# Softmax attention in phases over all four blocks, with the products by keys of the last two key blocks packed

## What was changed

The layer no longer loops over blocks. First all 16 token tiles are normalised, transposed, projected and roped; then the 32 groups of all blocks (NG) run as one sequence of slots; the output projection of the first 12 token tiles is done in the last slot, that of the last 4 behind it. The bias of q, k and v is added by a product with ones on TensorE instead of by VectorE, and ScalarE instead of VectorE reads v. The products by keys have 11 units a group (KEY_UNITS) instead of 16: those of the third key block go two to a bank, those of the fourth four to a bank, with one mask product and one exponential for each bank. The stacking, the output transposes and the normalisation have other places in a slot.

```diff
+    KEY_UNITS = [(0, h, 1) for h in range(HG)] + [(1, h, 1) for h in range(HG)] + [(2, 0, 2), (2, 2, 2), (3, 0, HG)]
+    KEY_AT, KEYS_TO = [0, 1, 2, 3, 4, 5, 6, 7, 8, 10, 12], [4, 8, 10, 11]
+    NK = len(KEY_UNITS)
     NPB, NSB = 3, 3
-
-    STACK_AT, SCORE_STEPS, NEG_AT, OUT_AT, LAST_AT = [8, 10], 12, 14, 5, 1
+    NT = NB * BT
+    NG = NB * NHG
+
+    STACK_AT, READ_Q_AT, READ_K_AT = [3, 11], 4, 14
+    LAST_AT, OUT_AT, NORMALISE_AT = 1, 7, 10
+    SCORE_STEPS, NEG_AT = 12, 14
     STACK_FIRST = [4, 11]
-    ROOT_AT, NORM_AT = 5, 9
-    READ_Q_AT = 9
-    READ_K_AT, NORMALISE_AT = 14, 8
...
+        def slots(engine, slot):
+
+
+            for G in range(3):
+                slot(G, G % 2)
+            with engine.Fori(0, (NG - 6) // 2) as t:
                 for p in range(2):
+                    slot(2 * t + p + 3, 1 - p)
+            for G in range(NG - 3, NG):
+                slot(G, G % 2)
...
+        def y_bank(n):
+
+            return p_ps[n % 2] if n >= NT - BT else s_ps[2]
...
+            def qkv(b, i):
...
+                for k in range(KD):
+                    nc.tensor.matmul(p_ps[n % NPB][:, :], x[:, k, i * P:(i + 1) * P], w[:, k, 0:2 * D],
+                                     start=(k == 0), stop=False)
+                nc.tensor.matmul(p_ps[n % NPB][:, :], ones[:, :], bias_rows[:, 0:2 * D], start=False, stop=True)\
+                    .then_inc(qk_ps, 1)
...
+                nc.tensor.matmul(bank, ones[:, :], bias_rows[:, 2 * D:3 * D], start=False, stop=True).then_inc(v_ps, 1)
...
+            def keys(G, par, u):
+
+                kj, h0, nh = KEY_UNITS[u]
                 N = S - kj * P
+                bank = p_ps[u % NPB][:, 0:nh * N].rearrange("p (h n) -> p h n", h=nh)
...
+                if u >= NPB:
+                    pe.wait_ge(exped, G * NK + u - NPB + 1)
+                elif not at(G, 0):
+                    pe.wait_ge(exped, G * NK)
+                for h in range(nh):
+                    nc.tensor.matmul(bank[:, h, :], kz[:, par, h0 + h, kj * P:(kj + 1) * P], qn[:, par, kj * P:S],
+                                     start=(h == 0), stop=False, skip_group_check=True)
+                nc.tensor.matmul(bank[:, :, 0:P], identb[:, :], maskb[:, :].unsqueeze(1).to_broadcast([P, nh, P]),
+                                 start=False, stop=True, skip_group_check=True).then_inc(by_keys, 1)
...
+            def slot(G, par):
+                first, last = at(G, 0), at(G, NG - 1)
+                stacking = not last and not at(G, NG - 2)
                 for u in range(NU):
+                    if not last:
+                        for a in range(-(-NU * u // SCORE_STEPS), min(NU, -(-NU * (u + 1) // SCORE_STEPS))):
+                            score(G + 1, 1 - par, a)
+                    if u in KEY_AT:
+                        keys(G, par, KEY_AT.index(u))
+                    if u == LAST_AT and not first:
+                        weigh(G - 1, 1 - par, BT - 1)
+                    if u == OUT_AT and not first:
+                        out_tokens(G - 1)
+                    if stacking and u in STACK_AT:
+                        stack(G + 2, par, STACK_AT.index(u))
+                    if u % HG == HG - 1 and u > HG:
+                        weigh(G, par, u // HG - 1)
+                    if u == NEG_AT and not last:
+                        neg(G + 1, 1 - par)
+                    if last and 2 <= u < NT - BT + 3:
+                        if u < NT - BT + 2:
+                            features(u - 2)
+                        if u > 2:
+                            project_out(u - 3)
+
+            transpose_x(0)
+            for n in range(NT):
+                qkv(n // BT, n % BT)
+                if n % BT == 1 and n // BT + 1 < NB:
+                    transpose_x(n // BT + 1)
...
+            stack(0, 0, 0)
+            stack(0, 0, 1)
+            for u in range(NU):
+                score(0, 0, u)
+                if u in STACK_FIRST:
+                    stack(1, 1, STACK_FIRST.index(u))
+            neg(0, 0)
+            pe.wait_ge(k_stacked, 2)
+            slots(pe, slot)
+            weigh(NG - 1, (NG - 1) % 2, BT - 1)
+            out_tokens(NG - 1)
+            features(NT - BT)
+            for n in range(NT - BT, NT):
+                if n + 1 < NT:
+                    features(n + 1)
+                project_out(n)
+                if n == NT - BT:
+                    transpose_x(NB)
...
+            def exps(G, u):
+
+                kj, h0, nh = KEY_UNITS[u]
+                N = S - kj * P
+                act.wait_ge(by_keys, G * NK + u + 1)
+                if h0 == 0 and (kj >= 2 or not at(G, 0)):
+                    act.wait_ge(weighted, BT * G + kj - 1)
+                nc.scalar.activation(ex[:, kj % 2, h0:h0 + nh, 0:N],
+                                     p_ps[u % NPB][:, 0:nh * N].rearrange("p (h n) -> p h n", h=nh), ACT.Exp)\
+                    .then_inc(exped, 1)
```

More of the change, by code:

```diff
@@ L1730, in softmax_attention, with at, k_bank, x_banks @@
         block = ctx.enter_context(nc.Block())
-        def groups(engine, slot, b):
-            slot(b, 0, 0)
-            with engine.Fori(0, NHG // 2 - 2) as t:
+        def slots(engine, slot):
+            for G in range(3):
+                slot(G, G % 2)
+            with engine.Fori(0, (NG - 6) // 2) as t:
                 for p in range(2):
[L1738 to L1763, removed]
+                    slot(2 * t + p + 3, 1 - p)
+            for G in range(NG - 3, NG):
+                slot(G, G % 2)
+        def at(G, n):
+            return isinstance(G, int) and G == n
+        def k_bank(G):
+            return p_ps[1] if at(G, 0) or at(G, 1) else t_ps
+        def x_banks(b):
+            return (p_ps[2], s_ps[2]) if b == NB else (o_ps, t_ps)
+        def y_bank(n):
+            return p_ps[n % 2] if n >= NT - BT else s_ps[2]
+        def split(compute, engine, G, par):
+            if not (isinstance(G, int) and G < 2):
                 engine.wait_ge(neg_psum, G - 1)
-            if at(g, 1):
+            if at(G, 1):
                 engine.wait_ge(stacked, G)
@@ L1768, in split @@
             highs, low = [(0, 1), (0, 2)], [2, 1]
-            srcs = [qkr[:, :, s, ds(g * HG * BD, HG * BD)].rearrange("p t (h d) -> p t h d", h=HG)
-                    for s in range(2)]
+            srcs = [qkr[:, s, :, ds(G, 1), :].rearrange("p t a (h d) -> p (t a) h d", h=HG) for s in range(2)]
             for s in range(2):
@@ L1801, in place_k @@
-            def place_k(b, g, par):
-                G = b * NHG + g
+                    sp.dma_start(qz[rows, par, h, :].bitcast(F32), qs[rows, par, :].bitcast(F32))\
+                        .then_inc(q_placed[par], 16)
+            def place_k(G, par):
                 sp.wait_ge(k_stacked, G + 1)
-                if not (isinstance(g, int) and g < 2):
-                    sp.wait_ge(by_keys, NU * (G - 1))
+                if not (isinstance(G, int) and G < 2):
+                    sp.wait_ge(by_keys, NK * (G - 1))
@@ L1807, in place_k @@
                 for h in range(HG):
                     rows = slice(h * 32, (h + 1) * 32)
[L1809 to L1818, removed]
@@ L1820, in _ @@
-            blocks(sp, lambda: None, body, lambda: None)
+                    sp.dma_start(kz[rows, par, h, :].bitcast(F32), ks[rows, par, :].bitcast(F32))\
+                        .then_inc(k_placed[par], 16)
+            for G in range(2):
+                place_q(G, G)
+                place_k(G, G)
+            with sp.Fori(0, NG // 2 - 1) as t:
+                for p in range(2):
+                    place_q(2 * t + p + 2, p)
+                    place_k(2 * t + p + 2, p)
         @block.tensor
@@ L1823, in _, with transpose_x @@
         def _(pe):
-            def stack(b, g, par, s):
-                G = b * NHG + g
-                bank = k_bank(g) if s == 1 else t_ps
+            def transpose_x(b):
+                pe.wait_ge(normalised, b + 1)
+                if b > 0:
+                    pe.wait_ge(xT_done, b)
+                if b == NB:
+                    pe.wait_ge(added, NT - BT)
+                for k in range(KD):
+                    for i in range(BT):
+                        last = nc.tensor.transpose(x_banks(b)[k][:, i * P:(i + 1) * P], c.xn[:, i, k * P:(k + 1) * P],
+                                                   c.ident[:, :])
+                last.then_inc(xT_ps, 1)
@@ new lines, in qkv @@
+            def qkv(b, i):
+                n = b * BT + i
+                if i == 0:
+                    pe.wait_ge(xT_done, b + 1)
+                if n == 0:
+                    pe.wait_ge(w_loaded, 16)
+                    pe.wait_ge(bias_set, 1)
+                if n >= NPB:
+                    pe.wait_ge(rope_a, n - NPB + 1)
+                x = xT[b % 2]
+                for k in range(KD):
+                    nc.tensor.matmul(p_ps[n % NPB][:, :], x[:, k, i * P:(i + 1) * P], w[:, k, 0:2 * D],
+                                     start=(k == 0), stop=False)
```

(283 more changed lines are left out.)

294 lines of the change are left out of this document (89 added, 205 removed).

## What the kernel has to compute

```python
x = x + _L0_attn_a_ref(_layernorm(x), ...)
x = x + _L0_ffn_ref(_layernorm(x), ...)
x = x + _L0_attn_b_ref(_layernorm(x), ...)
x = x + _L0_ffn_ref(_layernorm(x), ...)

def _L0_attn_b_ref(hidden_states, Wq, bq, Wk, bk, Wv, bv, Wo, bo):
    q = split_heads(hidden_states @ Wq.T + bq)
    k = split_heads(hidden_states @ Wk.T + bk)
    v = split_heads(hidden_states @ Wv.T + bv)
    q, k = apply_rope(...)           # twice, by position and by frame
    scores = jnp.einsum('bhqd,bhkd->bhqk', q, k) / math.sqrt(dh)
    scores = jnp.where(causal[None, None], scores, -jnp.inf)
    weights = jax.nn.softmax(scores, axis=-1)
    out = jnp.einsum('bhqk,bhkd->bhqd', weights, v)
    return out.transpose(0, 2, 1, 3).reshape(B, T, H * dh) @ Wo.T + bo
```

## Where the time went without the edit

| what | value |
|---|---|
| median of 3 runs | 2160.41 us (2160.15 to 2163.9) |
| the profiled execution, time | 2168.39 us |
| the profiled execution, span | 2166.6 us |
| mean granted TensorE clock, share of full speed | 0.951 |
| TensorE matmuls busy | 1956.8 us (90%) |
| VectorE busy | 1314.2 us (61%) |
| ScalarE busy | 870.7 us (40%) |
| GpSimd busy | 301.8 us (14%) |

### Profiler output for the unedited kernel

One profiled execution on the slowest core, in us unless ns is written; L12 is line 12 of the kernel. 1 busy time (PEld: TensorE's weight loads), 2 busy tenths in 40 slices (PEclk: granted clock), 3 DMA queues, 4 the chain that ended last, 5 costly groups with the idle time before them and its releaser, 6 DMA issues. The chain is left out here.

```text
span 2166.6 us, 32189 instructions
## 1 busy us (share of the span) xinstructions
PE 1956.8 (90%) x10832; PEld 1443.4 (67%) x10832; DVE 1314.2 (61%) x3112; ACT 870.7 (40%) x1517; POOL 301.8 (14%) x394
## 2 busy tenths in 40 slices
PE   6999999999799999999779979789798899999998
PEld 3666666666477888888545545455455777888887
DVE  4666666666485555555556566566565666555554
ACT  2333333333264443343225435345256554343332
POOL 1222212222000000100211111110210000100100
PEclk9999999999999999999869889989799899999999
DMA  9300000000216331311111011011010144223111
GB/s 342 105 1 1 1 0 0 0 1 1 67 50 151 84 94 46 99 41 48 63 26 33 11 34 31 14 34 26 18 33 20 52 88 135 76 66 94 46 51 53
DMA packets 66232, 115.68 MB, mean 53 GB/s; under 512 B 14264, under 2 KB 30776, under 8 KB 65720
## 3 DMA queue, kind: packets, MB, share of 16 engines
q1 hardware_dynamic: 66104, 114.05, 19.0%
HBM read 83.15 MB, written 24.04 MB: 49 GB/s over the span
## 5 line engine op out<-in xcount | busy, mean ns | idle before, releaser
L2099 DVE CUSTOM_DVE_ANT_0 b_ps_scores<-b_ps_scores,b_mask_wide 128x384 f32<-128x384 f32 (+3 forms) x512 | 245.7, 510 | 141.6 <-PE b_ps_scores L1854 138.4
L2244 ACT ACTIVATE b_exp<-b_ps_by_keys 128x256 f32<-128x256 f32 (+3 forms) x512 | 209.7, 441 | 166.0 <-PE b_ps_by_keys L1892 162.9
L1854 PE MATMUL b_ps_scores<-b_k_stack,b_q_stack_one 128*128 128x384 f32 (+3 forms) x512 | 190.5, 422 | 34.4 <-DMA b_q_stack_one<-b_q_stack 31.5
L1888 PE MATMUL b_ps_by_keys<-b_q_stack_neg,b_k_stack_one 128*128 128x256 f32 (+3 forms) x512 | 182.8, 376 | 14.4 <-ACT b_exp L2244 11.5
L1634 POOL CAST f_low_rank_stack<-f_soft_stack 64x1024 fp32r<-64x1024 f32 x64 | 71.2, 1112 | 804.7 <-PE f_ps_up L1116 666.7
L536 POOL TENSOR_TENSOR a_roped<-a_roped,a_rope_sin 128x512 f32<-128x512 f32 x80 | 123.8, 1547 | 414.2 <-DVE a_rope_sin L435 414.2
L1503 ACT ACTIVATE f_hidden_high<-f_gated 128x512 fp32r<-128x512 f32 (+1 forms) x120 | 75.8, 632 | 245.8 <-PE f_ps_down_low L1141 123.2
L1854 PEld LDWEIGHTS b_ps_scores<-b_k_stack,b_q_stack_one 128*128 128x128 f32 x512 | 103.1, 222 | 85.9 <-issue 42.5
L307 PE MATMUL a_ps_proj<-xT,a_w_qkv 128*128 128x512 f32 x320 | 154.2, 605 | 4.9 <-DVE a_rope_sin L435 4.7
L1503 ACT ACTIVATE f_low_rank_stack<-xT 64x1024 fp32r<-64x1024 f32 x128 | 135.0, 1055 | 54.6 <-DVE xT L1331 53.0
L1297 DVE TENSOR_TENSOR f_hidden_low<-f_gated,f_hidden_high 128x512 fp32r<-128x512 f32 (+1 forms) x120 | 82.7, 689 | 109.4 <-ACT f_hidden_high L1503 108.8
(11 more groups left out here) (252 smaller groups left out, 4702.6 us busy)
## 6 DMA issues: line engine op xcount, KB each, us to landing
f_scalar_rows<-scalars SPq DMA_DIRECT2D x64, 256.0 KB
soft_rows<-f_softT SPq DMA_DIRECT2D x8, 1024.0 KB, 7.1
f_soft_rows<-soft_rows SPq DMA_DIRECT2D x32, 256.0 KB, 3.2
b_k_stack_one<-b_k_stack SPq DMA_DIRECT2D x128, 64.0 KB, 2.0
f_scalar_rows<-scalars SPq DMA_DIRECT2D x64, 96.0 KB, 2.5
b_q_stack_one<-b_q_stack SPq DMA_DIRECT2D x128, 48.0 KB
w_copy<-in_w1p SPq DMA_DIRECT2D x1, 4800.0 KB, 27.0
e_first_layer<-in_w SPq DMA_DIRECT2D x1, 3840.0 KB, 38.8
```

What stands on the lines that cost most here:

```text
L1854: nc.tensor.matmul(s_ps[u % NSB][:, 0:N], qz[:, par, h, qi * P:(qi + 1) * P], ks[:, par, 0:N], start=True, stop=True).then_inc(scored, 1)
L1888: nc.tensor.matmul(bank[:, 0:N], kz[:, par, h, kj * P:(kj + 1) * P], qn[:, par, kj * P:S], start=True, stop=False, skip_group_check=True)
L2099: nc.vector.tensor_tensor_reduce(bank, bank, mask_s[:, S - (qi + 1) * P:S], -1.0, 3e38, ALU.add, ALU.min, nmax[:, qi, h:h + 1]).then_inc(m ...
L2244: nc.scalar.activation(ex[:, kj % 2, h, 0:S - kj * P], p_ps[u % NPB][:, 0:S - kj * P], ACT.Exp)\
```

## Measured

The kernel now needs 1.2% less time.

The changed kernel took 2139.72 us (median of 4 runs, 2131.46 to 2144.06) against 2162.15 us before: a ratio of 0.9882, 95% interval 0.9837 to 0.9926. By the medians it is 22.4 us faster, by the ratio 25 us: less than a third of the 80 us forecast, and outside the range. The profiled execution took 2131.46 us, its span is 2129.7 us, its mean granted clock 0.975.

What follows compares the result with a forecast made beforehand. TensorE was taken as the limit wherever slots overlap, but not between blocks. Savings of 72 us at three seams and 9 us in 31 slots, about 80 us off 2160, gave 2080 us, range 2052 to 2108 us.

Steps and rivals of the forecast that it cites:

- The seams: Between four blocks: three seams of 54.3 us each become 30.3 us, saving 24.0 us a seam, 72 us in all.
- A tile's projections: Projections of one token tile: 2.6 us before, put at 2.9 us with bias products, 11.6 us for four tiles.
- the work moved out of the seams: Per seam: 11.6 us for four tiles' projections and about 5.5 us for transposes in and output projection, hardly hidden.
- the three slots: In place of each seam comes one more overlapped slot, 13.2 us by the pace of the loop.
- The slots: TensorE's exponential waits, under 0.7 us a slot: earlier stacking saves 0.3 us in each of 31 slots, 9 us.
- The strongest way to the other side: Packed banks, handed on later, fail to cover exponentials: slots grow 3 us, 93 us over 31, about 2173 us; slower 0.03.

## Review

### Why the prediction was wrong: a stack asked for five units earlier than its maker delivers

The prediction was 2080 us, from 72 us saved at the seams between blocks and 9 us saved in the slots. Measured were 2139.7 us against 2162.2 us before. A slot is the work on one group of four heads, in 16 units; a seam is the stretch between the overlapped slots of one block and those of the next.

**The main cause.** The change moved the stacking of a coming group's tokens, in which TensorE transposes them, from unit 8 to unit 3 of a slot. GpSimd, which splits these tokens into high and low parts, does so behind a copy of v in its own order, and that copy waits for a product that TensorE issues at unit 1. So TensorE stood still for 45.5 us in 29 slots, and its clock fell to half in every second slot. With the split put ahead of the copy and nothing else altered the kernel took 2067.6 us instead of 2139.7 us, and the wait was zero. With the stacking, the output transposes and the normalisation put back to their old units instead, it took 2091.7 us.

**The seams: right in sum.** The trace gives a ledger of the attention layer, cut where ScalarE reads the negated stack (the queries with their row maxima) of a block's first and last group:

| us | before | changed | split ahead |
|---|---|---|---|
| start of the layer to the first slot | 49.2 | 83.0 | 83.2 |
| overlapped slots | 28 x 13.74 = 384.8 | 31 x 15.16 = 469.9 | 31 x 12.82 = 397.5 |
| three seams between blocks | 158.5 | none | none |
| last slot and output | 28.2 | 35.8 | 37.4 |
| sum | 620.7 | 588.7 | 518.1 |

Outside the overlapped slots the layer had 49.2 + 158.5 + 28.2 = 235.9 us and has 118.8 us. Three more slots of 13.74 us take 41.2 us of that back, so the seams gave 75.9 us, where 72 us were forecast. A tile's projections took 2.93 us with the bias products, where 2.9 us were put. Part of the closeness is luck: the work moved out of the seams added 33.8 us ahead of the slots and 7.6 us behind them, 41.4 us where 51.3 us were put, while the seams were 4.4 us shorter than put and the three slots 1.6 us longer. The ledger is of one execution each, that of the changed kernel the fastest of its four; so the layer is 32.0 us shorter in it where the medians differ by 22.4 us.

**The slots: the step that failed.** The prediction took TensorE's waits for the exponential, under 0.7 us a slot, and counted 0.3 us of them saved in each of 31 slots "with the earlier stacking". Instead a slot grew by 15.16 - 13.74 = 1.42 us, 44.0 us in all. The step looked at a wait to be taken away and put at nothing the wait of the earlier stacking for its own tokens. That could be read ahead of the run, from GpSimd and TensorE in a slot of the kernel before:

```profile
1299.57 0.29 POOL L2042 COPY b_v_ones<-b_v 128x128 f32 x1 [10.76 <-PE b_ps_out L1904]
1300.18 1.02 POOL L1773 CAST b_stack_tokens<-b_qk_roped 128x128 fp32r x4 [0.32 <-issue]
1301.38 0.88 POOL L1778 TENSOR_TENSOR b_stack_tokens<-b_qk_roped,b_stack_tokens 128x128 fp32r<-128x128 f32 x2 [0.18 <-POOL b_stack_tokens L1773]
```

```profile
1304.33 0.52 PE L1839 MATMUL b_ps_transposed<-b_ident_f32r,b_stack_tokens 128*128 128x128 f32 x4
...
1306.29 0.54 PE L1839 MATMUL b_ps_transposed<-b_ident_f32r,b_stack_tokens 128*128 128x128 f32 x4
```

The split ended at 1302.3 us, 2.1 us ahead of the stack at unit 8. The stacks at units 8 and 10 start 1.96 us apart, about 1 us a unit, so at unit 3 TensorE would have asked about 4.9 us earlier, some 2.8 us before the split was done (an estimate from these rows).

The wait that the step did count was none of TensorE's products. It is a gap of 0.62 us a slot in the weight loader, while TensorE runs products with v for 0.85 us, and the changed kernel has it too, at the same place. The earlier stacking did save something, but elsewhere, and it shows only with the split ahead: a slot then takes 0.92 us less than before, 28.5 us over 31 slots. Of this, 0.43 us is idle time of TensorE: its waits for the DMA that places the stacked queries and for ScalarE's reading of the stack, 12.0 and 5.6 us over the 28 slots before, are gone, and its waits for VectorE's split of the row maxima took part of that back (8.2 us in 28 slots before, 16.6 us in 31). The other 0.49 us is busy time, at a mean clock of 0.99 in place of 0.93 to 0.94. With the stacking, the output transposes and the normalisation at their old units, the wait for that DMA was 6.4 us and a slot took 13.65 us, 0.83 us more than with the split ahead.

**The strongest way to the other side: right that slots grow, wrong in cause.** It had each slot growing by 3 us, 93 us in all, by banks that hold the products by keys of two or four heads (packing) and so are handed on later. They grew by 44.0 us in all. But with the packing alone undone the kernel took 2141.4 us, within the spread of the changed kernel, and the wait for the split was 45.6 us. Where TensorE didn't wait for the split, the kernel took 2067.6 us packed and 2067.7 us unpacked. So packing neither lengthened nor shortened the slots; it took 15.7 us off ScalarE's busy time, which did not set their pace.

**The clock.** A pair of slots of the changed kernel took 30.56 us, and 25.66 us with the split ahead. Of the 4.90 us between them, 3.13 us are the two pauses at the stack (1.72 and 1.41 us) and about 1.75 us a stretch of 3.5 us at a granted clock of 0.51 that follows one of them. So the pauses cost half as much again as they last. Over 29 slots, 2.45 us a slot makes 71 us; the slots of the two kernels differ by 72.4 us, their medians by 72.1 us. The Trainium skill, "TensorE: Matmul & The Clock Gate", section "A second HAM failure mode: psum-queue depth-cycling", tells of a kernel whose short idle times between groups of matmuls make the clock swing between half and full; this trace agrees, with 0.51 and 1.00 in neighbouring stretches.

**The order on GpSimd.** In a slot of the changed kernel GpSimd stood idle for 12.11 us ahead of its copy of v, until the product with v ended (the copy started at 1239.92 us), while the split behind it had been free to go since 1237.4 us. The Trainium skill, "TensorE: Matmul & The Clock Gate", section "Architectural detail: the array is 16× 32×32, not 1× 128×128", says that each of GpSimd's Q7 cores takes its queue strictly first in, first out; the trace agrees: the split started 0.24 us behind the end of the copy, and ahead of it, at the transposes of the negated stack, once the order was altered.

### What to carry to other kernels

When a step is asked for earlier, follow its inputs back through the engine that makes them, in that engine's own order: the step ahead of the maker counts, not only the maker. An engine that is 14% busy can set the pace of one that is 90% busy by the order of two short steps, and exchanging them was worth 72 us here. Merging small operations pays only on the engine or the wait that ends a slot; here it took time off two engines and none off the kernel.

### What was not expected of the hardware

Pauses of TensorE no longer than 1.8 us were enough to go with a halved clock. With 45.5 + 16.6 us of waits in the slots it fell in every second slot of the loop (0.94 over the slots). With the stacking, the output transposes and the normalisation at their old units, and 25.6 + 6.4 us of waits, it fell in every fifth (0.94), though none of these waits was longer than 0.85 us between 1200 and 1500 us. With the split ahead, and 16.6 us of waits, the clock was 1.00 from 1200 to 1500 us, where none was longer than 0.55 us. Yet in the kernel before a slot of 16.40 us had a clock of 0.79, with no wait longer than 0.55 us in the seven slots of its block either. So the longest pause alone does not decide. What exactly lets the clock fall these runs do not separate.
